# Expert weights copied to all partitions by DMA through a scratch in memory, with VectorE's side work placed at other steps of the expert loop

**Trace summary.** How to read it: one execution, slowest core, us unless ns; L and a number is a source line. 1 busy time by engine, 2 the same in 40 slices (tenths; PEclk the granted TensorE clock), 3 DMA queues, 4 the chain that set the end, 5 groups by cost and what they waited for, 6 DMA issues and landing times.

```text
span 1870.8 us, 81894 instructions
## 1 busy us (share of the span) xinstructions
PE 1754.8 (94%) x35719; PEld 1406.0 (75%) x35719; DVE 1461.4 (78%) x3391; ACT 1077.9 (58%) x2352; POOL 601.4 (32%) x474
## 2 busy tenths in 40 slices
PE   6999999999999999999999999999799999999997
PEld 5777887878888787777888877778666666666664
DVE  5878888887887888787877878788668787878785
ACT  5665565656566556555665665556365555555553
POOL 4222322322322222232222322232134444444443
PEclk9999999999999999999999999999999999999999
DMA  7000000000000000000000000000000000000000
GB/s 209 4 9 9 4 9 4 9 5 8 9 4 9 4 9 9 4 9 3 9 4 9 4 9 9 4 9 4 8 6 23 12 23 12 23 12 23 12 17 12
DMA packets 28657, 26.99 MB, mean 14 GB/s; under 512 B 1928, under 2 KB 23696, under 8 KB 28304
## 3 DMA queue, kind: packets, MB, share of 16 engines
q1 hardware_dynamic: 28304, 21.77, 3.9%
HBM read 13.38 MB, written 4.19 MB: 9 GB/s over the span
## 4 chain that ended last, share of the span: by engine, by line
PE 78%; DVE 10%; issue 7%; ACT 4%; DMA 0%; POOL 0%; DVEq 0%; POOLq 0%; SPq 0%; ACTq 0%
PE bank L516 11%; PE bank L518 9%; PE bank L517 9%; PE bank L649 8%; PE bank L604 7%; PE bank L659 5%; PE bank L635 5%; PE bank L607 5%; PE bank L556 5%; PE bank L566 4%; PE bank L623 3%; PE bank L592 2%; ACT v_sb L967 2%; DVE v_sb L1508 2%; PE bank L834 1%
## 5 line engine op out<-in xcount | busy, mean ns | idle before, releaser
L448 POOL TENSOR_TENSOR rn_sb<-ss_sb,expo 128x8 f32<-128x8 f32 x128 | 213.5, 1668 | 776.9 <-DVE ss_sb L1264 776.9
L1219 DVE TENSOR_TENSOR qq_sb<-qq_sb,tot_sb 128x512 f32<-128x512 f32 (+1 forms) x384 | 262.9, 685 | 192.9 <-PE bank L604 150.0
L1219 DVE TENSOR_TENSOR k_sb<-k_sb,tot_sb 128x512 f32<-128x512 f32 (+1 forms) x384 | 323.5, 842 | 6.0 <-PE bank L607 5.9
L992 ACT ACTIVATE at_sb<-diag_sb 32x256 f32<-32x256 f32 x256 | 106.0, 414 | 169.7 <-DVE diag_sb L1231 165.0
L967 ACT ACTIVATE v_sb<-bank,rn_sb 128x128 f32<-128x128 f32 x512 | 139.1, 383 | 81.5 <-PE bank L518 78.7
L604 PEld LDWEIGHTS bank<-qq_sb,k_sb 128*32 128x32 f32 x12288 | 128.3, 110 | 59.2 <-issue 45.0
L604 PE MATMUL bank<-qq_sb,k_sb 128*32 128x16 f32 x12288 | 149.0, 185 | 23.1 <-issue 21.5
L956 ACT ACTIVATE a_sb<-bank 128x512 f32<-128x512 f32 x128 | 76.4, 598 | 159.2 <-PE bank L518 153.1
L649 PE MATMUL bank<-v_sb,at_sb 128*128 128x128 f32 x1024 | 153.0, 293 | 5.3 <-DVE res L1271 2.9
L1108 ACT ACTIVATE sq_sb<-bank 128x512 f32<-128x512 f32 x160 | 95.6, 598 | 101.0 <-PE bank L518 99.7
L484 POOL TENSOR_TENSOR wq_lo<-v_sb,wq_hi 128x512 fp32r<-128x512 f32 x80 | 103.9, 1299 | 145.5 <-ACT wq_hi L1115 145.5
(11 more groups left out here) (198 smaller groups left out, 4358.0 us busy)
## 6 DMA issues: line engine op xcount, KB each, us to landing
x_nat<-in_L_attn_x_dram SPq DMA_DIRECT2D x16, 256.0 KB, 3.6
x_nat<-x_all SPq DMA_DIRECT2D x16, 256.0 KB, 2.4
out_dram<-k_sb SPq DMA_DIRECT2D x16, 256.0 KB, 2.3
ew_raw<-in_L_ffn_exp_w_dram SPq DMA_DIRECT2D x3, 512.0 KB, 5.3
qq_sb<-in_L_attn_Wq_dram SPq DMA_DIRECT2D x1, 512.0 KB, 3.8
qq_sb<-in_L_attn_Wk_dram SPq DMA_DIRECT2D x1, 512.0 KB, 5.7
k_sb<-in_L_attn_Wg_dram SPq DMA_DIRECT2D x1, 512.0 KB, 6.5
k_sb<-in_L_attn_Wv_dram SPq DMA_DIRECT2D x1, 512.0 KB
```

The costliest lines, as they stand in the source:

```text
L448: nc.gpsimd.tensor_tensor(rn_sb[par][:, i, :, :].rearrange("p h c -> p (h c)"), ss_sb[:, i * G:(i + 1) * G], expo[:, 0:G], ALU.pow).then_i ...
L1219: return nc.vector.tensor_tensor(view, view, by, ALU.mult)
```

**Timings so far.**

- time, median of 3 runs: 1863.56 us (1863.16 to 1868.34)
- the profiled execution: its time, its span: 1872.54 us, 1870.8 us
- mean granted TensorE clock: 0.986
- TensorE busy: 1754.8 us, 94%
- TensorE weight loads: 1406.0 us, 75%
- VectorE busy: 1461.4 us, 78%
- ScalarE busy: 1077.9 us, 58%
- GpSimd busy: 601.4 us, 32%
- chain that ended last: TensorE 78%, VectorE 10%, issue 7%, ScalarE 4%
- moved by DMA: 26.99 MB

**Reference program.**

```python
x = _layernorm(x + attention(x))
h = x @ lin0_w + lin0_b
h = _silu(h @ swi1_w1 + swi1_b1) * (h @ swi1_w2 + swi1_b2)
scores = softmax(h @ gate_w.T, axis=-1)
topv, topi = jax.lax.top_k(scores, 4)
topv = topv / jnp.sum(topv, axis=-1, keepdims=True)
combine = jnp.zeros((t, E)).at[jnp.arange(t)[:, None], topi].set(topv)
g = _silu(jnp.einsum('td,edh->eth', h, exp_w1))
u = jnp.einsum('td,edh->eth', h, exp_w3)
yexp = jnp.einsum('eth,ehd->etd', g * u, exp_w2)
routed = jnp.einsum('te,etd->td', combine, yexp)
shared = _silu(h @ sh_w1) * (h @ sh_w3) @ sh_w2
h = routed + shared
h = h @ lin1_w + lin1_b
h = _silu(h @ swi2_w1 + swi2_b1) * (h @ swi2_w2 + swi2_b2)
out = _layernorm(x + h)
```

**Patch.** The token's weights of one tile are transposed to one row for each expert (in fp32, not as three bf16 parts), copied by ScalarE to `comb_t`, and written by DMA to a scratch in memory. From there three DMAs with a stride of zero over the partitions bring them to eight buffers `cw` on all 128 partitions: experts one to four with the first, five to seven with the second, the eighth with the third. The spreading matmuls, their selection matrix and its set-up are gone. VectorE multiplies the silu by `cw` first, which does not need u, and then by u. Routing is made one tile ahead: `weights_t` of the next tile is at step 8. The other side work is placed at other steps, the variance and the output of the second normalisation one tile later. Those of the last two tiles follow the loop.

```diff
--- before.py
+++ after.py
@@ -99,9 +99,6 @@
         ew2 = [sb(f"ew2_{part}", [128, NE * D], f32r) for part in ("hi", "lo")]
         ew_raw = sb("ew_raw", [128, 3, NE * FH])
         ew1_raw, ew3_raw, ew2_raw = (ew_raw[:, i, :] for i in range(3))
-        PARTS = 3
-        spread = sb("spread", [PARTS * E, E, 128], bf16)
-        eye_bf = sb("eye_bf", [128, 128], bf16)
         gate_rows = sb("gate_rows", [E, D])
         gate_t = sb("gate_t", [128, C])
         lin_b = sb("lin_b", [128, 2])
@@ -163,9 +160,11 @@
         r_sb = [w[:, 0:T] for w in wvo]
         xt32 = k_sb[1][:, 0:T]
         comb = sb("comb", [128, NC, E])
-        comb_rest = sb("comb_rest", [128, NC, E])
-        comb_parts = sb("comb_parts", [128, NC, PARTS, E], bf16)
-        comb_t = sb("comb_t", [PARTS * E, T], bf16)
+        comb_t = sb("comb_t", [E, T])
+        HE = E // 2
+        cw_all = ew_raw[:, :, :].rearrange("p i n -> p (i n)")
+        cw = [cw_all[:, e * T:(e + 1) * T] for e in range(E - 1)] + [e_sb[:, 0:T]]
+        cw_dram = nc.dram_tensor("cw_dram", (2, E, T), fp32, kind="Internal").ap()
         lg = sb("lg", [128, NC, E])
         lmax = sb("lmax", [128, NC])
         ex = sb("ex", [128, NC, E])
...
@@ -369,19 +369,40 @@
             with sp.Fori(1, B) as b:
                 next_x(b)
 
-            def ffn_io(b, first=False, last=False):
-
-                for par in range(2):
-                    n = b + par
-
-                    if not (first and par == 0):
-                        sp.wait_ge(f_x1T, n)
-                    if first and par == 1:
-
-                        sp.wait_ge(x1_done, B)
-                    sp.dma_start(x_nat[:, :, :], x_all[:, bass.ds(n * NC, NC), :]).then_inc(nat_in, 16)
-                    if not first:
-                        store(n - 2, par)
+            def load_x1(n):
+
+                if n > 0:
+                    sp.wait_ge(f_x1T, n)
+                if n == 1:
+
+                    sp.wait_ge(x1_done, B)
+                sp.dma_start(x_nat[:, :, :], x_all[:, n * NC:(n + 1) * NC, :]).then_inc(nat_in, 16)
+
+            def spread_weights(n):
+
+                sp.wait_ge(a_ct, n + 1)
+                if n > 1:
+                    sp.wait_ge(cw_in[0], (n - 1) * 16)
+                    sp.wait_ge(cw_in[1], (n - 1) * 32)
+                sp.dma_start(cw_dram[n % 2], comb_t[:, :]).then_inc(ct_out, 16)
+                if n == 0:
+
+                    sp.wait_ge(e_lo, 3)
+                    sp.wait_ge(qk_full, B * NP * STEPS)
+                rows = cw_dram[n % 2]
+
+                def to_all(lo, hi):
+
+                    return bass.AP(rows.tensor, rows.offset + lo * T, [[0, 128], [1, (hi - lo) * T]])
+
+                sp.wait_ge(ct_out, (n + 1) * 16)
+                if n > 0:
+                    sp.wait_ge(v_gu, (n - 1) * NE + NS + HE)
+                sp.dma_start(cw_all[:, 0:HE * T], to_all(0, HE)).then_inc(cw_in[0], 16)
+                if n > 0:
+                    sp.wait_ge(v_gu, n * NE)
+                sp.dma_start(cw_all[:, HE * T:(E - 1) * T], to_all(HE, E - 1)).then_inc(cw_in[1], 16)
+                sp.dma_start(cw[E - 1], to_all(E - 1, E)).then_inc(cw_in[1], 16)
 
             def store(n, par):
                 sp.wait_ge(x1_done, B + n + 1)
@@ -389,9 +410,13 @@
 
             sp.wait_ge(x1_done, 1)
             sp.wait_ge(xt_full, B)
-            ffn_io(0, first=True)
-            with sp.Fori(1, B // 2) as i:
-                ffn_io(2 * i)
+            load_x1(0)
+            for n in range(B):
+                if n + 1 < B:
+                    load_x1(n + 1)
+                spread_weights(n)
+                if n > 1:
+                    store(n - 2, n % 2)
             store(B - 2, 0)
             store(B - 1, 1)
             for par in range(2):
...
@@ -487,12 +508,13 @@
                 for par in range(2):
                     for e in range(NE):
                         low_gc(b + par, par, e)
-                        if e == 4 and not (first and par == 0):
-                            ln_rstd(B + b + par - 1)
+                        if e == 0 and not first:
+                            ln_rstd(B + b + par - 2)
 
             ffn(0, first=True)
             for i in range(1, B // 2):
                 ffn(2 * i)
+            ln_rstd(2 * B - 2)
             ln_rstd(2 * B - 1)
 
 
@@ -799,8 +821,9 @@
             def head_gate(n, par):
 
                 pe.wait_ge(v_xt32, n + 1)
+                await_count(pe, a_ct, n)
                 for c in range(NC):
-                    mm = nc.tensor.matmul(h0_ps[:, c * C:(c + 1) * C], xt32[:, c * C:(c + 1) * C], gate_t[:, :],
+                    mm = nc.tensor.matmul(ct_ps[:, c * C:(c + 1) * C], xt32[:, c * C:(c + 1) * C], gate_t[:, :],
                                           start=True, stop=True)
                 mm.then_inc(f_gate, 1)
 
@@ -808,8 +831,7 @@
 
                 pe.wait_ge(v_comb, n + 1)
                 for c in range(NC):
-                    mm = nc.tensor.matmul(h0_ps[0:PARTS * E, c * C:(c + 1) * C],
-                                          comb_parts[:, c, :, :].rearrange("p i e -> p (i e)"), eye_bf[:, :], start=True, stop=True)
+                    mm = nc.tensor.transpose(ct_ps[0:E, c * C:(c + 1) * C], comb[:, c, :], ident[:, :])
                 mm.then_inc(f_ct, 1)
 
             def up(n, par, e):
@@ -824,15 +846,6 @@
                 three_passes(u_ps[e % 2][:, :], lambda i: ew3[i][:, expert(e) * FH:(expert(e) + 1) * FH],
                              lambda i: xt_sb[par][i][:, :]).then_inc(f_u, 1)
 
-            def spread_weights(n, e):
-
-                if e == NS:
-                    pe.wait_ge(a_ct, n + 1)
-                    await_count(pe, v_gu, n * NE)
-                else:
-                    pe.wait_ge(v_gu, n * NE + e)
-                nc.tensor.matmul(cb_ps[:, :], spread[:, expert(e), :], comb_t[:, :], start=True, stop=True).then_inc(f_cb, 1)
-
             def down(n, par, e):
 
                 pe.wait_ge(p_gc, n * NE + e + 1)
@@ -863,38 +876,29 @@
                     for e in range(NE):
                         up(n, par, e)
 
+                        if e == 8 and has_next:
+                            weights_t(n + 1)
                         if e < LAG and has_prev:
                             down(n - 1, 1 - par, NE + e - LAG)
                         if e >= LAG:
                             down(n, par, e - LAG)
-                        if e >= NS:
-                            spread_weights(n, e)
                         if e == 0 and has_next:
 
-                            pe.wait_ge(v_lg, n + 1)
+                            pe.wait_ge(v_xt32, n + 1)
+                            await_count(pe, res_done, B + n - 1)
                             head_x(n + 1)
-                        if e == 1:
-                            if has_next:
-
-                                pe.wait_ge(a_x1T, n + 2)
-                                pe.wait_ge(v_x1T, n + 2)
-                            weights_t(n)
-                        if e == 2:
-
-                            pe.wait_ge(a_ct, n + 1)
-                            if has_next:
-                                head_z(n + 1)
-                        if e == 3 and has_prev:
+                        if e == 1 and first and par == 0:
+                            weights_t(0)
+                        if e == 2 and has_next:
+                            head_z(n + 1)
+                        if e == 5 and has_prev:
                             if has_next:
 
                                 pe.wait_ge(v_xt32, n + 2)
                             tail_z(n - 1)
-                        if e == 4 and has_prev:
+                        if e == 8 and has_prev:
                             tail_h(n - 1)
-                        if e == 6 and has_next:
-                            if has_prev:
-
-                                pe.wait_ge(res_done, B + n)
+                        if e == 4 and has_next:
                             head_gate(n + 1, 1 - par)
 
 
...
@@ -1116,7 +1120,8 @@
 
             def take_weights_t(n):
                 act.wait_ge(f_ct, n + 1)
-                nc.scalar.activation(comb_t[:, :], h0_ps[0:PARTS * E, :], ACT.Copy).then_inc(a_ct, 1)
+                await_count(act, ct_out, n * 16)
+                nc.scalar.activation(comb_t[:, :], ct_ps[0:E, :], ACT.Copy).then_inc(a_ct, 1)
 
             def take_r(n):
                 act.wait_ge(f_down, (n + 1) * NE)
@@ -1142,18 +1147,20 @@
                             high_gc(n - 1, 1 - par, NE - 1)
                         if e == 0 and has_next:
                             head_x(n + 1)
-                        if e == 1:
-                            take_weights_t(n)
+                        if e == 1 and first and par == 0:
+                            take_weights_t(0)
                         if e == 2 and has_prev:
                             take_r(n - 1)
                         if e == 2 and has_next:
```

(94 more changed lines are left out.)

**Estimate beforehand.** TensorE was taken to bound the stage of the experts at 31.30 us a tile. Saving 16 x 4.3 = 69 us, less 6 for first tile and end, is 63 us: 1800 us predicted, between 1785 and 1822.

**Outcome.** New time over old: 0.9956, so close to no change.

| | before | after |
|---|---|---|
| median of 20 runs | 1868.11 us | 1859.21 us |
| ratio, fast runs | | 0.9956, 95% interval 0.9941 to 0.9971 |
| span of the profiled execution | 1870.8 us | 1856.8 us |
| TensorE busy | 1754.8 us | 1694.0 us |
| stage of the experts, from the first transposes of x to the end | 523.7 us | 516.6 us |

The kernel is faster by 0.44%, and the interval leaves out 1. In the two profiled executions the attention stage, which the change does not touch, differs by 7 us (it ends at 1347.08 and 1340.19); in the stage of the experts the difference is 7.1 us, and this agrees with the 8.9 us of the medians.

The account below looks back on a forecast made before the run.

Parts of the forecast that it names:

- TensorE as the bound before: Stage of the experts: TensorE limits a tile of 31.30 us, busy for 28.89 of 30 us, VectorE for 23.62.
- 0.51 us for each of the eight matmuls: Each tile: every spreading matmul taken off TensorE saves 0.51 us, eight save 4.1 us.
- the 26.8 us that the forecast had before stalls: Each tile: length without the eight spreading matmuls and one 0.41 us wait for VectorE, about 26.8 us.
- 0.2 us of new stalls a tile: Each tile: some VectorE side work waits for the exponential or TensorE, adding 0.2 us, so 27.0 us a tile.
- The saving of 4.3 us a tile: Each of 16 tiles: 27.0 us, 4.3 us less than before, 69 us in all.
- The argument for 0.2 us: Each tile: VectorE's 24.6 us, less under 1 us for four small operations, stays below 26.8 with little left.
- The broadcast as the strongest danger: Each tile: broadcast lands 5 us late and eats the whole saving; about 1875 us, chance of slower 0.05 for both dangers.
- The other danger named: Stage of the experts: VectorE with its new waits becomes the longer engine; about 1875 us, chance of slower 0.05 for both dangers.
- First tile about 4 us: First tile: weights are made only one step ahead, so about 4 us of the broadcast is exposed.
- End 2 us: End of the kernel: a leftover normalisation costs 2 us.

**Why the prediction had the direction right and the size wrong.**

The forecast was 1800 us from 1863.56, 63 us less; measured were 8.9 us less by the medians. The direction was right with little to spare: of 31.3 us a tile 0.6 us were gained. Step by step:

- TensorE as the bound before, and 0.51 us for each of the eight matmuls that spread the tokens' weights over the partitions: right. From the last pass of `down`, the product with an expert's second weights, to the second pass of the next step took 0.97 us with the spreading matmul and 0.45 us without. Less the three waits of the changed kernel a tile is 25.7 us (30.07 - 4.39), even below the 26.8 us that the forecast had before stalls.
- 0.2 us of new stalls a tile: this is the term that failed. They are 4.39 us a tile at full clock. TensorE waits 1.93 us for the low part of r (r is the sum of the experts' outputs of the tile before; until its low part is taken, `down` cannot write the bank), 1.51 us for the routing weights of the next tile and 0.95 us for h (the gated product of the last layers of the tile before). All three come from VectorE. In 5 of 12 tiles the granted clock also fell to 1.2 GHz behind the last of them, which made the tile 31.6 in place of 30.07 us. The saving of 4.3 us a tile became 1.2 us at full clock and 0.6 us in the mean.
- The argument for 0.2 us was that VectorE's busy time, put at 24.6 us a tile less under 1 us for four small operations that go, is below 26.8 us. It did not fall: it was 25.1 us a tile. And this sum cannot show waits of this kind. VectorE works in the order of the program, as the rows of its timeline do, and what TensorE needs next stood behind work that nothing needed soon: the variance and the output of the second normalisation before the low part of r, the end of the routing before h. VectorE itself waited 4.2 us a tile for other engines and was still late here.
- Counted busy time also held time in which VectorE stood still. 3.9 us a tile are instructions held up by GpSimd's 1.3 us instruction; the last instruction of the variance (`ve`, 4 elements a partition) took 1.27 us. With GpSimd's instruction shortened to 16 of 512 tokens VectorE was busy for 21.4 us a tile, 3.7 less. The change raised the hold-ups from 2.4 us: it put the variance, the output, a product and the pick of the experts beside GpSimd's instructions, and the first product of a routed expert now has both inputs (silu and weight) in SBUF, the on-chip memory that VectorE and GpSimd both read, where the old one had one in a bank of PSUM, TensorE's output memory.
- The broadcast as the strongest danger: wrong for the kernel as changed. In one tile it was asked for 4.3 us before the tile began, landed in 4.7 us and was first used 6.6 us after that. Left out from the second tile on, the waits stayed the same to 0.1 us in 12 tiles and the ratio was 0.9970 (0.9949 to 0.9992) against 0.9956 (0.9941 to 0.9971). It becomes a limit once the tile is faster and the broadcast is asked for one step later, as told below. The other danger named was VectorE as the longer engine. By busy time it was not (25.1 of 30.7 us); its late products took most of the gain, and did not make the kernel slower.
- First tile about 4 us: in the first tile TensorE waited 3.4 us for a product that itself waited for the broadcast, near the forecast. The second interval between transposes of x was 30.51 us against 28.81 before. End 2 us: from the last transposes of x to the end there were 74.6 us against 74.85, so the saving of the last tile was lost there too. Neither matters beside 4.39 us in each tile.

The main cause of the small gain: TensorE's work and old waits fell by 5.6 us a tile (31.30 - 25.7; 4.1 us are spreading matmuls, 1.1 us waits of before, the rest is not broken down). Of these, 4.39 us went into waits for VectorE and 0.65 us into the slower clock, and 0.6 us is left. Four kernels show where the waits come from:

- With the routing weights alone moved from step 8 to step 9 of the loop over ten experts, and h ahead of the end of the routing, most tiles at full clock took 29.0 us. VectorE's busy time stayed at 25.0 us, so the hold-ups were still there, and the 1.1 us gained are the order's alone.
- With the normalisation moved from steps 0 and 1 to steps 4 and 5 as well, most tiles took 27.5 us and the kernel 0.9735 (0.9689 to 0.9781) of the time before. VectorE was busy for 23.1 us a tile, so this move took hold-ups away too.
- With the order left alone and GpSimd's instruction shortened to 16 of 512 tokens, a tile took 27.0 us. The held-up instructions returned to their own lengths (`ve` 0.2, the outputs 1.12, the product 0.68 us), the wait for r was gone and that for the routing weights fell from 1.35 to 0.30 us of idle time. The wait for h stayed.
- With both moves and the short instruction it took 26.4 us in most tiles, near the 25.7 us that TensorE needs.

The two remedies overlap: they give 2.6 and 3.1 us, and together 3.7 us. So neither the order nor the hold-ups alone is the cause; the waits arise because work that TensorE needs stands late on an engine that is also held up for 3.9 us a tile. How much of the 3.1 us comes from hold-ups and how much from GpSimd's shorter time itself was not separated. In both kernels with the later routing weights and the later normalisation, VectorE's first product with the broadcast weights also waited for the DMA, 1.8 and 2.2 us a tile, as the broadcast is asked for one step later there. In three of 12 tiles of each the chain of waits runs through it: those tiles took 29.7 to 29.8 us beside 27.5, and 27.0 beside 26.4. What these kernels would take with an earlier broadcast was not measured.

The Trainium skill, page "SBUF — State Buffer", section "Who interferes with whom", says that a VectorE instruction with two inputs in SBUF contends with a GpSimd instruction that reads SBUF, and `tensor_scalar` in a two-port mode with any of GpSimd's, for a shared pair of ports, and that the later one waits for the whole of the other's instruction. The trace agrees: `ve` (two inputs in SBUF) 1.27 and `k_sb` (`tensor_scalar`) 2.09 for 1.11 us end with or behind GpSimd's instruction, while the products with one operand in a bank stayed at 0.69 us. The same section says that DMA does not contend with a compute engine. Without the broadcast VectorE's instructions had the same lengths (2.09 for the four outputs, 0.68 for the products), which agrees.

**What to carry to other kernels.**

When work is taken off the limiting engine, ask of each wait it will have next which instruction releases it and what stands ahead of that on its own in-order engine; busy time below the tile's length does not answer this. Put what the limiting engine needs first and leave the rest for the idle time of the helper. Read durations of tiny instructions: one of 4 elements that took 1.27 us, and 0.16 us elsewhere in this case, was held up, and its time is counted as busy. And when a reordering makes the loop faster, look again at what had room before: the broadcast cost nothing at 30 us a tile, and VectorE waited for it at 27.

**What was not expected of the hardware.**

- GpSimd's instruction of 1.29 us held VectorE's by up to its whole length, and was held itself: it took 1.62 us at 1609.69, when a product of VectorE with both inputs in SBUF ran beside it.
- The granted clock fell to 1.2 GHz (passes 0.43 us apart, for four to six intervals) right behind waits of 1.5 and 0.95 us, in 5 of 12 tiles and not in the other 7, with the same waits in each. With waits of 0.3 and 0.8 us, in the kernel with GpSimd's instruction shortened, it did not fall in any of 12.
- One MB broadcast to 128 partitions from 8 KB of memory landed in 4.8 us, 768 KB in 5.4 us. DMA issues of the kernel after (size, us to landing):

```profile
ew_raw<-cw_dram SPq DMA_DIRECT2D x16, 1024.0 KB, 4.8
ew_raw<-cw_dram SPq DMA_DIRECT2D x16, 768.0 KB, 5.4
```
